# Forming D*u on TensorE, closing the scan with one VectorE operation, and new turns of the two streams

### What does this kernel compute?

```python
def step(h, inp):                      # over 64 positions; h is (batch, 256, 16)
    u_t, d_t, b_t, c_t = inp
    h = jnp.exp(d_t[:, :, None] * a) * h + d_t[:, :, None] * b_t[:, None, :] * u_t[:, :, None]
    y_t = jnp.einsum('bds,bs->bd', h, c_t)
    return (h, y_t)
...
y = ys.transpose(1, 0, 2)
y = y + u * D_param                    # the term that the change moves
y = y * jax.nn.silu(x_gate)
return y @ out_proj_w
```

```python
x = x + mamba(layernorm(x))
x = x + cross_attention(layernorm(x), ctx)
x = x + moe_gated(layernorm(x))
x = x + self_attention(layernorm(x))
x = x + cross_attention_2(layernorm(x), ctx)
x = x + moe_relu(layernorm(x))
```

### What does the change do?

The D*u of the setup (two VectorE operations into `y_sum`) goes. Instead VectorE builds two diagonal matrices `d_diag` of D, and a new step `direct` on TensorE multiplies them with u and opens the sum in bank 0, in front of the first `add`. `gate_y` is then one VectorE operation that reads the sum from PSUM, multiplies it by the gate and writes into `y_gated`, which is the place of `du`. The turns of all four engines that take them are new. Two pairs of semaphores are merged (`bc_done`, `b2_done`); `setup` counts two stages.

```diff
--- before.py
+++ after.py
@@ -56,6 +56,8 @@
 
 HALF, ROW, IDENT, ONES = 1, 2, 4, 10
 
+DIAG_SET, RATES_SET = 1, 2
+
 
 K_CAUSAL = 0
 K_SEL = K_CAUSAL + S
@@ -156,6 +158,8 @@
         steps += [("scan", t, s), ("weigh", t, s)]
         if t == 0 and s == STEPS - 1:
             steps += [("keys0", t, 0), ("keys0", t, 1)]
+        if s == 0:
+            steps.append(("direct", t))
         steps.append(("add", t, s))
         if t == 0 and s == STEPS // 2:
             steps.append(("masks", t))
@@ -189,20 +193,20 @@
 
 TURNS = {
     "tensor": (
-        1, 1, 1, 1, 1, 1, 1, 3, 2, 1, 9, 1, 3, 1, 5, 4, 3, 1, 1, 1, 2, 1, 1, 1, 1, 2, 1, 1,
-        3, 1, 1, 1, 1, 3, 9, 2, 1, 1, 1, 1, 1, 2, 3, 1, 1, 3, 1, 1, 2, 1, 1, 1, 1, 1, 1, 3,
-        1, 1, 3, 3, 1, 1, 1, 1, 1, 1, 2, 1, 1, 2, 1, 1, 3, 1, 1, 3, 1, 1, 1, 1, 2, 1, 1, 1,
-        1, 2, 2, 1, 1, 3, 1, 2, 2, 17, 1, 1, 1, 1),
+        1, 1, 1, 1, 1, 2, 5, 1, 1, 1, 2, 1, 5, 1, 3, 1, 5, 4, 1, 1, 2, 2, 1, 1, 3, 2, 1, 2,
+        4, 1, 1, 2, 3, 2, 10, 4, 2, 2, 2, 4, 1, 1, 1, 1, 2, 1, 1, 1, 1, 4, 1, 1, 1, 1, 2, 2,
+        1, 1, 1, 1, 3, 1, 1, 2, 1, 1, 3, 1, 1, 3, 1, 1, 1, 1, 2, 4, 2, 1, 1, 3, 1, 1, 1, 1,
+        3, 9, 1, 8, 1, 2),
     "scalar": (
-        4, 1, 1, 2, 5, 3, 1, 1, 3, 3, 1, 1, 2, 1, 1, 1, 2, 1, 2, 2, 2, 1, 1, 1, 1, 1, 3, 1,
-        4, 3, 1, 1, 4, 4, 1, 2, 1, 1, 1, 1, 2, 1, 1, 2, 1, 1, 2, 2, 4, 1, 1, 1, 2, 2, 1, 1,
-        2, 1, 1, 2, 2, 4, 2, 12),
+        4, 2, 3, 1, 1, 1, 1, 1, 2, 1, 2, 3, 2, 1, 1, 1, 1, 1, 1, 1, 2, 1, 2, 2, 1, 1, 2, 1,
+        1, 1, 3, 1, 3, 1, 1, 1, 2, 1, 1, 1, 2, 2, 1, 3, 1, 1, 1, 1, 1, 2, 2, 2, 1, 1, 1, 2,
+        5, 1, 1, 1, 2, 1, 1, 2, 2, 1, 1, 6, 1, 4, 1, 1, 1, 1, 1, 6),
     "gpsimd": (
-        4, 2, 4, 1, 1, 2, 1, 1, 2, 4, 4, 4, 2, 2, 2, 2, 2, 4),
+        4, 1, 1, 1, 3, 1, 2, 2, 1, 5, 4, 4, 3, 2, 1, 1, 3, 5),
     "vector": (
-        0, 1, 10, 2, 1, 1, 2, 1, 1, 2, 7, 4, 4, 1, 1, 3, 6, 4, 1, 1, 4, 2, 9, 2, 2, 1, 2, 4,
-        1, 3, 2, 1, 1, 4, 2, 7, 1, 1, 2, 2, 1, 2, 3, 1, 3, 2, 1, 1, 4, 2, 2, 1, 2, 7, 1, 7,
-        1, 6, 1, 1, 1, 1),
+        6, 1, 4, 2, 1, 1, 2, 1, 1, 2, 6, 2, 1, 2, 4, 1, 1, 3, 8, 4, 4, 1, 5, 1, 2, 1, 3, 3,
+        2, 4, 1, 3, 2, 2, 1, 5, 2, 5, 1, 1, 2, 2, 1, 2, 3, 1, 2, 1, 1, 1, 1, 1, 2, 2, 1, 1,
+        3, 2, 1, 6, 1, 1, 2, 2, 1, 9, 1, 2),
 }
 
 
@@ -309,7 +313,9 @@
         b_dt, ones_row = rows_of_dt[0:1, 0, :], rows_of_dt[0:1, 1, 0:P]
         late = sb("late", [P, 2, NC, T])
         delta, du = (late[:, i] for i in range(2))
-        u_act, gate_act, y_sum = (sb(n, [P, NC, T]) for n in ("u_act", "gate_act", "y_sum"))
+        u_act, gate_act = (sb(n, [P, NC, T]) for n in ("u_act", "gate_act"))
+        y_gated = du
+        d_diag = sb("d_diag", [P, NC, P])
         bc_split, bc_mid = sb("bc_split", [96, T], BF16), sb("bc_mid", [96, T], BF16)
         bc_res = sb("bc_res", [96, T])
 
@@ -362,7 +368,8 @@
         inproj_done, conv_mid, conv_done, u_ready, gate_ready = signals("inproj_done conv_mid conv_done u_ready gate_ready")
         wstep_ready, const_ready = signals("wstep_ready const_ready")
 
-        z_done, bc_done, split_ready, soft_step, delta_ready = by_stream("z_done bc_done split_ready soft_step delta_ready")
+        z_done, split_ready, soft_step, delta_ready = by_stream("z_done split_ready soft_step delta_ready")
+        bc_done = signal("bc_done")
         b_spread, c_spread, c_copied, decay_ready, bu_done, scan_done, hc_done, y_added = by_stream(
             "b_spread c_spread c_copied decay_ready bu_done scan_done hc_done y_added")
         yg_ready, mamba_done = by_stream("yg_ready mamba_done")
@@ -378,7 +385,7 @@
 
         route_done, route_read, top_ready, tope_ready, gate_w = by_stream("route_done route_read top_ready tope_ready gate_w")
         up_done, tanh_done, h0_done, h1_act, h1_dve, down_done, acc_done = by_stream("up_done tanh_done h0_done h1_act h1_dve down_done acc_done")
-        gateT_done, gateT_ready, b2_done, b2_added = by_stream("gateT_done gateT_ready b2_done b2_added")
+        gateT_ready, b2_done, b2_added = by_stream("gateT_ready b2_done b2_added")
         dve_step = signal("dve_step")
         warm = sb("warm", [P, WARM_COLUMNS], BF16)
         warm_ready = signal("warm_ready")
@@ -520,7 +527,7 @@
                 if t == 0:
                     pe.wait_ge(loaded["mamba"], 16)
                     pe.wait_ge(u_ready, NC)
-                    step_inputs(t).then_inc(bc_done[t], 1)
+                    step_inputs(t).then_inc(bc_done, 1)
                     pe.wait_ge(wstep_ready, 1)
                     step_rates(t).then_inc(z_done[t], 1)
                     turn_ctx()
@@ -587,12 +594,22 @@
                     ins = mm(at(t, 1)[:, i * P:(i + 1) * P], sel[:, n:n + 1].to_broadcast([96, P]), bc_split[:, cols(t)])
                 ins.then_inc(c_spread[t], 1)
 
+            def direct(t):
+
+                pe.wait_ge(setup, DIAG_SET)
+                if t == 0:
+                    pe.wait_ge(delta_ready[t], 1)
+                else:
+                    pe.wait_ge(kx_lin[t], 1)
+                for c in range(NC):
+                    mm(at(t, 0)[:, c * P:(c + 1) * P], d_diag[:, c, :], u_act[:, c, cols(t)], c == 0, False)
+
             def add_states(t, s):
 
                 pe.wait_ge(hc_done[t], summed_by(t, s))
                 pieces = PAIR if t == 0 or s >= SUMMED else 1
                 for i in range(pieces):
-                    ins = mm(at(t, 0, NC * P), ident, weighed[:, s % RING, i].rearrange("p c t -> p (c t)"), s == 0 and i == 0,
+                    ins = mm(at(t, 0, NC * P), ident, weighed[:, s % RING, i].rearrange("p c t -> p (c t)"), False,
                              s == STEPS - 1 and i == pieces - 1)
                 ins.then_inc(y_added[t], 1)
 
@@ -600,7 +617,7 @@
                 pe.wait_ge(loaded["shape"], 16)
                 pe.wait_ge(yg_ready[t], 1)
                 for c in range(NC):
-                    ins = mm(at(t, 2, D), y_sum[:, c, cols(t)], w_out[:, c, :], c == 0, c == NC - 1)
+                    ins = mm(at(t, 2, D), y_gated[:, c, cols(t)], w_out[:, c, :], c == 0, c == NC - 1)
                 ins.then_inc(mamba_done[t], 1)
 
             def queries0(t, j):
@@ -746,7 +763,7 @@
                 b = GATE_SLOT % RING
                 pe.wait_ge(b2_loaded, 16)
                 pe.wait_ge(gate_w[t], 2)
-                pe.transpose(at(t, b, P)[0:E], gate[:, t, :], ident).then_inc(gateT_done[t], 1)
+                pe.transpose(at(t, b, P)[0:E], gate[:, t, :], ident).then_inc(b2_done[t], 1)
                 pe.wait_ge(gateT_ready[t], 1)
                 mm(at(t, b)[:, P:2 * P], gateT[:, cols(t)], b_2[:]).then_inc(b2_done[t], 1)
 
@@ -775,7 +792,7 @@
             in_proj()
             fuse_steps()
             fill(bank(5), WARM_CONV)
-            run("tensor", {"keep_warm": keep_warm, "steps": steps_of, "spread": spread, "add": add_states, "keys0": keys0, "values_c": values_of_context, "context": context, "gate_y": gate_y, "norm": norm, "queries0": queries0,
+            run("tensor", {"keep_warm": keep_warm, "steps": steps_of, "spread": spread, "direct": direct, "add": add_states, "keys0": keys0, "values_c": values_of_context, "context": context, "gate_y": gate_y, "norm": norm, "queries0": queries0,
                  "scores0": scores0, "probs": probs, "values0": values0, "out0": out0, "project1": project1, "queries_x": queries_x,
                  "scores1": scores1, "values1": values1, "turn_out": turn_out, "out1": out1, "route": route, "up": up, "down": down,
                  "expert_bias": expert_bias})
@@ -798,7 +815,7 @@
 
                 if s == 0:
                     act.wait_ge(delta_ready[t], 1)
-                    act.wait_ge(setup, 1)
+                    act.wait_ge(setup, RATES_SET)
                 if s >= RING:
                     act.wait_ge(scan_done[t], s - RING + 1)
                 elif t == 1:
@@ -885,7 +902,7 @@
                     ins.then_inc(h1_act[t], 1)
 
             def expert_bias(t):
-                act.wait_ge(gateT_done[t], 1)
+                act.wait_ge(b2_done[t], 1)
                 act.copy(gateT[:, cols(t)], at(t, GATE_SLOT % RING, P)[0:E]).then_inc(gateT_ready[t], 1)
 
 
@@ -1011,7 +1028,7 @@
                                        0.0, ALU.mult, ALU.add).then_inc(scan_done[t], 1)
 
             def steps_of(t):
-                dve.wait_ge((bc_done, z_done)[t][t], 1)
+                dve.wait_ge(z_done[t] if t == 1 else bc_done, 1)
                 if t == 1:
                     dve.wait_ge(soft_step[t], 1)
                 bc = ps[0:96, 2, 0:P] if t == 0 else ps[0:96, 7, 2 * P:3 * P]
@@ -1022,8 +1039,10 @@
                 link(dve.tensor_copy(bc_mid[64:96, c], bc_res[64:96, c]))
                 dve.tensor_tensor(bc_split[64:96, c], bc_res[64:96, c], bc_mid[64:96, c], ALU.subtract).then_inc(split_ready[t], 1)
                 if t == 0:
+                    dve.wait_ge(ones_set, IDENT)
                     for k in range(NC):
```

(10 more changed lines are left out.)

### What did one profiled run look like?

The page is one execution under the profiler, slowest core; times in us unless marked ns, Lnnn a source line. Parts: engine busy times, 40 slices in busy tenths (PEclk is TensorE's granted clock), DMA queues, the critical chain, the costliest instruction groups (busy, mean ns, idle before and its releaser), DMA issues.

```text
span 169.2 us, 3605 instructions; the slowest of 8 cores (164.4 to 169.2 us)
## 1 busy us (share of the span) xinstructions
PE 149.1 (88%) x1379; PEld 119.8 (71%) x1379; DVE 122.3 (72%) x337; ACT 74.7 (44%) x202; POOL 39.5 (23%) x57
## 2 busy tenths in 40 slices
PE   7698579889897996999997799899799899889994
PEld 2386558676384773999986399686469779788993
DVE  2245799989999996479976997886795765545852
ACT  3136798916976690053260062342137136142310
POOL 5200066850877366200203000201200200100000
PEclk9999999999999999599999999999999999999999
DMA  5899999994000000000000000000000000000001
GB/s 84 249 299 360 326 343 365 336 343 151 0 4 0 4 2 0 0 4 0 0 6 0 4 0 4 0 2 0 0 6 0 4 0 0 4 0 0 0 4 31
DMA packets 2195, 12.40 MB, mean 73 GB/s; under 512 B 377, under 2 KB 1026, under 8 KB 1666
## 3 DMA queue, kind: packets, MB, share of 16 engines
q1 hardware_dynamic: 1744, 11.71, 21.4%
q10 hardware_dynamic: 434, 0.47, 1.1%
HBM read 12.04 MB, written 0.13 MB: 72 GB/s over the span
## 4 chain that ended last, share of the span: by engine, by line
issue 27%; PE 25%; DVE 9%; POOL 3%; ACT 0%; POOLq 0%; DVEq 0%
PE ps L458 24%; DVE swept L1010 2%; POOL rstd L919 1%; DVE xn L993 1%; PE ps L472 1%; POOL swept L938 1%; DVE ps L1002 1%; DVE late L1104 1%; POOL scores L947 1%; PE ps L637 1%; POOL x_res L927 0%; DVE x_res L1197 0%; DVE Kx L1047 0%; DVE stats L986 0%; DVE row_sum L1083 0%
## 5 line engine op out<-in xcount | busy, mean ns | idle before, releaser
L458 PE MATMUL ps<-xT,pack_moe 128*128 128x128 f32 x256 | 35.8, 286 | 0.4 <-ACT xT L787 0.4
L458 PEld LDWEIGHTS ps<-xT,pack_moe 128*128 128x128 f32 x256 | 32.4, 198 | 2.2 <-issue 2.1
L938 POOL TENSOR_TENSOR swept<-swept,c_copy 128x512 f32<-128x512 f32 x16 | 20.3, 1271 | 31.0 <-DVE swept L1010 29.1
L809 ACT ACTIVATE decay<-late,pack_mamba 128x128 f32<-128x128 f32 x64 | 20.3, 393 | 2.3 <-DVE late L1033 2.3
L919 POOL TENSOR_TENSOR rstd<-var_eps,half 128x1 f32<-128x1 f32 x12 | 6.6, 549 | 62.4 <-DVE var_eps L988 62.4
L1010 DVE TENSOR_TENSOR_SCAN swept<-decay,ps 128x512 f32<-128x512 f32 x16 | 19.5, 1221 | 1.7 <-DVE ps L1002 0.5
L1197 DVE SCALAR_TENSOR_TENSOR x_res<-ps,gate,x_res 128x128 f32<-128x128 f32 x32 | 11.1, 348 | 9.6 <-PE ps L458 8.6
L787 ACT COPY xT<-ps 128x128 f32<-128x128 f32 x12 | 3.1, 266 | 32.5 <-PE ps L472 32.5
L458 PE MATMUL ps<-swept,ident 128*128 128x256 f32 x54 | 14.8, 396 | 2.0 <-POOL swept L938 1.9
L458 PE MATMUL ps<-pack_moe,pack_front 128*128 128x128 f32 x96 | 14.2, 284 | 0.2
L458 PE MATMUL ps<-pack_moe,swept 128*128 128x128 f32 x96 | 13.8, 279 | 0.0
(11 more groups left out here) (162 smaller groups left out, 259.6 us busy)
## 6 DMA issues: line engine op xcount, KB each, us to landing
pack_moe<-in_moe SPq DMA_DIRECT2D x1, 4120.0 KB, 34.7
pack_moe<-in_moe SPq DMA_DIRECT2D x1, 3076.0 KB, 23.8
pack_attn<-in_attn SPq DMA_DIRECT2D x1, 1088.0 KB, 13.9
pack_keys<-in_keys SPq DMA_DIRECT2D x1, 1024.0 KB, 9.8
pack_attn<-in_attn SPq DMA_DIRECT2D x1, 514.0 KB, 24.0
pack_front<-in_steps SPq DMA_DIRECT2D x1, 512.0 KB, 7.0
pack_attnx<-in_attnx SPq DMA_DIRECT2D x1, 385.0 KB, 14.2
pack_shape<-in_shape SPq DMA_DIRECT2D x1, 326.0 KB, 11.6
```

Of the source, the lines that this page charges most:

```text
L458: return pe.matmul(out_ap, lhsT, rhs, start=start, stop=stop)
L809: ins = act.activation(decay[:, s % RING, i, c, :], delta[:, c, cols(t)], ACT.Exp, scale=a_neg[:, c, n:n + 1])
L938: pool.tensor_tensor(weighed[:, s % RING], state[:, s % RING], c_rows, ALU.mult).then_inc(hc_done[t], 1)
```

### How fast was the old version?

| | |
|---|---|
| median of 3 runs | 170.89 us (170.38 to 171.66) |
| profiled execution, slowest core | span 169.2 us (cores from 164.4 to 169.2) |
| TensorE matmuls | 149.1 us busy, 88% |
| TensorE weight loads (run beside matmuls) | 119.8 us, 71% |
| VectorE | 122.3 us, 72% |
| ScalarE | 74.7 us, 44% |
| GpSimd | 39.5 us, 23% |
| chain of work that ended last | issue 27%, TensorE 25%, VectorE 9%, GpSimd 3% |

### What was predicted before the run?

VectorE was taken to bound the kernel up to about 66 us, TensorE to carry the chain behind the scan. The sum was 170.9 - 1.0 + 0.2 - 0.7 = 169.4 us, range 167.2 to 171.4 us.

### Did it help?

Change in run time: +2.2%.

The changed kernel takes 174.68 us (median of 4 runs, 174.19 to 175.01) against 170.81 us before: 3.9 us more, with a ratio of 1.022 (95% interval 1.017 to 1.027). The forecast was 169.4 us.

What follows compares the result with a forecast made beforehand.

Steps and rivals of the forecast that it cites:

- That VectorE bounds the sweeps, and that one operation of 0.42 us closes a scan where two had been 0.45 us apart: Sweeps up to about 66 us: VectorE bounds, busy 9.51 of 10 us; merging the closing operations saves 0.45 us per stream.
- 1.0 us of gain, of which the four added TensorE products take back 0.2: Both streams' scans: VectorE work saves 1.0 us; four TensorE products of 0.286 us, mostly hidden, put 0.2 us on the path.
- VectorE's order is unchanged up to the end of stream 1's scan: VectorE up to stream 1's scan end: order read as unchanged; only later attention and expert turns laid anew; no size.
- A better interleave of the later turns gives 0.7 us: Later turns, TensorE idle in 12% of the span: perhaps 0.7 us gained, a guess; a worse interleave costs as much or more.
- The way to the other side, a bad line-up behind 70 us with a stall of 1 us, 172.9 us: Behind 70 us: stall of some 1 us, 1.1 us of products unhidden, gain lost; 172.9 us; slower by over 1%: 0.14.
- Range: Whole kernel: 167.2 to 171.4 us around the predicted 169.4 us.

### Why was the prediction wrong?

The main cause of the slower kernel is the new order of turns, through TensorE's clock. With the old operations under the new turns the kernel took 174.72 us, as the changed one (174.68); with the changed operations under the old turns it took 170.26 us against 170.70 before. The new turns leave TensorE waiting in two stretches, 30 to 34 us (busy 2.38 of 4 us) and 134 to 138 us (2.74 of 4 us) on the slowest core. Behind them the granted clock fell to 0.50, 1.2 GHz, and eight expert products took 2.07 us where they take 1.06 us. With 11 products of zeros put into those holes, and nothing else changed, the clock stayed full in both stretches on all eight cores and the kernel took 171.24 us: 3.4 of the 3.9 us came back. The Trainium skill, in TensorE: Matmul & The Clock Gate, A second HAM failure mode: psum-queue depth-cycling, tells of a kernel in which short rests between groups of matmuls make the clock swing between its two levels; the trace agrees, since the longest single rest ahead of the early fall was 1.62 us.

The rest is a collision. The new order lets GpSimd run beside two mask operations of VectorE, which took 1.85 us from start to end where they took 0.6. This put 1.2 us on every core by the ninth sweep and opened the early hole: with the two moved to where GpSimd rests they took 0.57 us in sum and TensorE was busy 1.79 of 2 us in 30 to 32 us instead of 0.73. With that move and 8 products of zeros ahead of the later holes the kernel took 168.89 us against 171.18, and 144.4 us from first sweep to last operation. About 0.6 us of that comes from the moved operations themselves and not from the turns, so as an estimate the new order without its two side effects stands at 145.0 us, against 145.2 us measured for the changed operations under the old order: by itself it costs nothing and gives next to nothing.

Point by point:

- **That VectorE bounds the sweeps, and that one operation of 0.42 us closes a scan where two had been 0.45 us apart**: right, as the timeline after shows.
- **1.0 us of gain, of which the four added TensorE products take back 0.2**: mis-sized. Of the 0.8 us, 0.1 us lies ahead of the first sweep, in the setup, and came as said (two VectorE operations of 0.28 us instead of 0.35). Behind it the forecast leaves 0.7 us; under the old turns the time from the first sweep to the last operation fell from 145.36 to 145.20 us, 0.16 us. The four products were read as 4 times 0.286 us, but they are eight instructions in the trace (1387 matmuls against 1379) and take 0.61 us in one stream and 0.71 in the other from start to end, 1.3 us. And they were counted as hidden while TensorE waits for weighed states, where under the old turns TensorE had no such wait. VectorE then waited 0.34 and 0.77 us for TensorE's rows of b, waits that the kernel before did not have: the first for the direct products alone, the second also because they made GpSimd late, so that it ran into a VectorE operation and took 1.49 us instead of 1.04.
- **VectorE's order is unchanged up to the end of stream 1's scan**: true, and the wrong thing to read. The turns of TensorE and ScalarE had moved in that stretch, and with them the times of GpSimd. GpSimd's operation on the context's keys started 8.7 us after the first sweep instead of 10.05, because ScalarE delivered them sooner, and with the product behind it held VectorE's unchanged operations up.
- **A better interleave of the later turns gives 0.7 us**: this is the step that failed most, a guess with no row behind it. On undisturbed cores the new order was 1.05 us longer, on the slowest core 150.1 us from first sweep to last operation against 146.7 on the slowest before, and with the collision and the clock repaired it is worth 0.2 us by the estimate above, not 0.7.
- **The way to the other side, a bad line-up behind 70 us with a stall of 1 us, 172.9 us**: the right direction and too small (its own terms, 170.9 + 1.0 + 1.1, make 173.0). A stall was priced by its own length. What made it expensive is that it also halves TensorE's clock afterwards: the rests in 134 to 138 us summed to 1.3 us, and cores with that stretch alone ended 2.8 to 3.1 us later than undisturbed ones of the same kernel.
- **Range**: the profile before had a slice at 5 tenths of the clock, near 69 us, and three of its eight cores had lost time to such a fall. That was a sign that the products of zeros that this kernel uses as fillers were fitted to one order of turns, and they were kept unchanged under another. Neither the sum nor the range had a term for the clock.

What stays open: why a hole brings the clock down on some cores and not on others of the same execution. The start of a core doesn't sort them: core 2 began its first sweep at 18.51 us and lost the clock, core 4 at 18.49 us with the same rests and kept it. Nor does the size of the hole alone: the kernel before had TensorE busy 2.63 of 4 us in 32 to 36 us on core 5 at full clock. No run here separates this.

### What carries over to other kernels?

When a change gives a tuned kernel a new order, its filler work is part of the order: look for the stretches in which TensorE newly rests, on all cores, before you price anything else, and refit the fillers. Price a rest on TensorE by its length plus what half a clock costs behind it, and remember that the slowest of eight cores decides, so that a fall that comes on some cores counts in full. Two engines that never wait for each other by a semaphore can still collide: an order unchanged on VectorE says nothing of its times if GpSimd's operations moved beside it. And when a repair moves work as well, take the gain of the move out before you credit the rest.

### What did the runs show of the hardware that was not expected?

- A VectorE operation of 0.29 us (bf16, 128x256, both inputs in SBUF) took 1.24 us beside a GpSimd product that had started 0.22 us before it, and ended 0.14 us behind that product's end. It works the other way too: a GpSimd product of 1.04 us took 1.49 us when a VectorE operation on the same tile had started 0.16 us before it.
- The clock fell behind stretches without any long rest: the longest before the early fall was 1.62 us, and near 138 us the rests on the slowest core were 0.17 to 0.46 us each.
- The fall isn't a property of the kernel alone. In one execution it came on cores 2, 5, 6 and 7 near 34 us and not on 0, 1, 3 and 4, which ran the same instructions with the same rests of 0.54 and 1.62 us ahead.
- Apart from the clock, the cores repeat themselves within some hundredths: 145.17 to 145.22 us from first sweep to last operation on all eight with the changed operations under the old turns, and 144.36 to 144.40 us on all eight with collision and holes removed.
